# The count matrix of a graph kernel: loops and degrees through TensorE, masks on ScalarE, one-hots by fives, and the input turned between the blocks

## Chip, core and metric

One core of a Trainium2 chip runs the whole program. The metric is device time in microseconds (us), from the start of an execution to its end; lower is better. A measurement of this kernel tells two versions apart from about 0.5%.

## What is computed

Four graph layers run one after the other on 1250 nodes, 768 features and 20000 edges: a GAT with four heads, a GCN, a GAT of two layers and a GCN of two layers, each with a residual and a layer norm. All use one edge list with self-loops added:

```python
loops = jnp.arange(N, dtype=edge_index.dtype)
src = jnp.concatenate([edge_index[0], loops])
dst = jnp.concatenate([edge_index[1], loops])
...
e = jax.nn.leaky_relu(as_n[src] + ad_n[dst], NEG_SLOPE)
e_max = jax.lax.stop_gradient(jax.ops.segment_max(e, dst, num_segments=N))
...
deg = jax.ops.segment_sum(jnp.ones_like(dst, dtype=x.dtype), dst, num_segments=n)
```

The kernel never gathers by edge. In its first stage it builds the 1250 x 1250 matrix C of edge counts (how many edges lead from source to destination, loops included), and later stages multiply dense matrices by entries of C. The stage leaves three things: C transposed in HBM (`counts_dram`), a mask per destination and source that marks where C is zero, for the segment maximum (`masks_dram`), and each node's degree (`deg`, and from it `dinv`).

## The kernel before

Five engines run programs of their own, each in a fixed order, and wait for one another by semaphores. SP issues most DMAs from one queue. The stages follow one another in `program`: `graph` (the count matrix), `turn_input`, `head_scores`, then products and aggregations of the layers.

`graph` works in ten blocks of P = 125 destinations (`graph_blocks`; block b is even or odd, r is 0 or 1). The edges come sorted by destination, and a block's edges lie in 20 columns of 125 edges. For each column VectorE makes two one-hots: `oh_src` (125 edges x 1250 sources, L1107) and `oh_dst` (125 edges x 125 destinations, L1108), each with five slots. TensorE multiplies them in three pieces of 416 or 418 sources (L1535) and adds up in the PSUM banks 3r to 3r + 2. When the 20 columns are summed:

- ScalarE copies the sums to `ct` (L823), with two buffers, r.
- GpSimd adds the identity on the block's diagonal (the loops, L691) and writes the mask `m_out` (L695), which SP stores.
- VectorE sums each row of `ct` for the degrees (L1113), inside the next block.
- TensorE transposes `ct` in ten pieces (L1544), inside the next block, ScalarE copies them to `c_out` (L811), and SP stores that (L543).

`turn_input` comes behind all blocks: the input x, ten blocks of 125 nodes, is loaded to four slots of `ev` (the first four at the start of the program, the others as slots come free), transposed by TensorE (six pieces a block, L1575) and copied to `XT` by ScalarE (L834). Meanwhile VectorE is already in `head_scores`: 48 dot products of rows of the weights (L1179). From these and `XT` TensorE computes the attention scores (L1647).

Of the kernel before, what the change touches and what calls it, by code (L numbers as in the profile page):

```python
# [27 lines left out]
ALU = mybir.AluOpType  # L28
# [6 lines left out]
P = 125  # L35
# [13 lines left out]
NONE = -1e30  # L49

# [4 lines left out]
ECP = (EC + 2 * SLACK + 4) // 5 * 5  # L55
OH = 5
W1_PIECES = 3
# [21 lines left out]
assert NC2 % 2 == 1 and T % 2 == 0 and T % RING == 0 and WIN % OH == 0 and ECP % OH == 0  # L79
# [3 lines left out]
def build(nc, x, src, dst, L0_W1, L0_a1s, L0_a1d, L0_b1, L0_W2, L0_a2s, L0_a2d, L0_b2, L1_W, L1_b,  # L83
# [9 lines left out]
    with ExitStack() as ctx:  # L93
# [112 lines left out]
        oh_src = graph("oh_src", [P, OH, N], BF16)  # L206
        oh_dst = graph("oh_dst", [P, OH, P], BF16)
# [24 lines left out]
        ct_loop, ct_deg, ct_turned, c_ready = sem("ct_loop"), sem("ct_deg"), sem("ct_turned"), sem("c_ready")  # L232
# [5 lines left out]
        x_in = [sem(f"x_in{i}") for i in range(4)]  # L238
# [156 lines left out]
        def graph_blocks(eng, block):  # L395

            block(0, 0, False)
            with eng.Fori(0, T // 2 - 1) as i:
                block(2 * i + 1, 1, True)
                block(2 * i + 2, 0, True)  # L400
            block(T - 1, 1, True)
# [117 lines left out]
        def _(sp):  # L519
            sp.sem_inc(c_stored, 1)  # L520

            def load_x(t):
                sp.dma_start(ev[:P, t % 4, :], x_blocks[t]).then_inc(x_in[t % 4], 16)

            def graph():
# [6 lines left out]
                for j, a in enumerate((L0_a1s, L0_a1d)):  # L532
                    sp.dma_start(a1_row[:, j * HEADS:(j + 1) * HEADS, :].rearrange("p h f -> p (h f)"),
                                 a.rearrange("(a h) f -> a (h f)", a=1).broadcast_to([128, HEADS * HID])).then_inc(a1_in, 16)
                for k in range(ROWS):
                    sp.dma_start(w1_rows[:, k, :], L0_W1[k * 128:(k + 1) * 128, :]).then_inc(rows_in[k], 16)
                for t in range(4):
                    load_x(t)
                with sp.Fori(0, T) as b:
                    hold(sp, m_ready, b + 1)  # L540
                    sp.dma_start(masks_dram[ds(b, 1)].rearrange("b p n -> (b p) n"), m_out[:]).then_inc(m_stored, 16)
                    hold(sp, c_ready, b + 1 + 1)
                    sp.dma_start(C_T[:, :, ds(b * P, P)], c_out[:]).then_inc(c_stored, 16)  # L543

            def turn_input():
                for t in range(4, T):
                    sp.wait_ge(xt_ready, t - 4 + 3)
                    load_x(t)
# [115 lines left out]
        def _(pool):  # L664
# [4 lines left out]
            def graph():  # L669
                nc.gpsimd.memset(ident[:], 0.0).then_inc(graph_step, 1)  # L670
                nc.gpsimd.memset(ones[:], 1.0).then_inc(graph_step, 1)
                pool.wait_ge(graph_step, 2)
# [14 lines left out]

                def block(b, r, _):
                    hold(pool, ct_out, b + 1)
                    diagonal = ct[:, r, ds(b * P, P)]  # L690
                    nc.gpsimd.tensor_tensor(diagonal, diagonal, ident[:P, :P], ALU.add).then_inc(ct_loop, 1)  # L691
                    hold(pool, ct_loop, b + 1)
                    if not isinstance(b, int) or b:
                        hold(pool, m_stored, 16 * b)
                    nc.gpsimd.tensor_scalar(m_out[:], ct[:, r, :], 0.0, NONE, ALU.is_equal, ALU.mult).then_inc(m_ready, 1)  # L695

                graph_blocks(pool, block)
# [102 lines left out]
        def _(act):  # L800
            act.sem_inc(c_ready, 1)

            def graph():
# [11 lines left out]
                def block(b, r, later):  # L815
                    if later:
                        turned_out(b - 1, 1 - r)
                        act.wait_ge(m_ready, b)
                        act.wait_ge(ct_deg, b)
# [4 lines left out]
                    last.then_inc(ct_out, 1)  # L824

                graph_blocks(act, block)
                turned_out(T - 1, 1)
                act.wait_ge(ct_deg, T)
# [8 lines left out]

            def turn_input():
                with act.Fori(0, T // 2) as i:
                    for r in range(2):  # L840
                        turned(2 * i + r, 2 * i + r, r, 4)
# [207 lines left out]
            program(act, Stages(graph, turn_input, head_scores, product_sum, product, columns, across, along, fold))  # L1049

        @block.vector
        def _(dve):
# [9 lines left out]
            def graph():  # L1062
# [17 lines left out]
                dve.wait_ge(graph_const, 5)  # L1080
# [13 lines left out]
                for j, (sorted_, all_) in enumerate(((WIN // OH - 2, ECP // OH - 2), (PER, 0), (WIN, ECP))):  # L1094
# [4 lines left out]
                turns = dve.value_load(params[0:1, 1:2], min_val=WIN // OH - 2, max_val=ECP // OH - 2)  # L1099
# [3 lines left out]
                def one_hot(b, j, slot):  # L1103
                    col = ds(nc.s_assert_within(stride * b + j, 0, ECP - 1, skip_runtime_bounds_check_because=
                                              "stride, turns and count come as (PER, ., WIN) or (0, ., ECP)"), 1)
                    dve.wait_ge(oh_used, count * b + j + 1)
                    nc.vector.tensor_scalar(oh_src[:, slot, :], iota[:], src_col[:, col], None, ALU.is_equal)  # L1107
                    nc.vector.tensor_scalar(oh_dst[:, slot, :], iota[:, 0:P], dst_col[:, col], None,  # L1108
# [786 lines left out]
```

## Time and profile before

| | |
|---|---|
| timed, median of 3 runs (lowest to highest) | 2312.23 us (2305.11 to 2313.48) |
| span of the profiled execution, first to last instruction | 2302.2 us |
| time around the span (no separate time of the profiled execution is recorded; against the median) | 10.0 us |
| busy share of the span: TensorE, VectorE, ScalarE, GpSimd | 81%, 63%, 32%, 22% |
| VectorE's one-hots of sources and destinations (L1107, L1108), 200 each | 112.9 and 89.9 us |
| TensorE's multiplications of them (L1535), 600 | 136.0 us busy, and 48.0 us idle before them |
| GpSimd's masks (L695), 10 | 45.1 us |

The span holds ten blocks that take up its first tenth; a busy share over the whole says nothing about them. They are read from the timeline: what stands in a block, who waits for whom, and what overlaps.

### The profile page before, as it was taken

Reading aid. Unit: us, or ns where it says so; the run is one execution under the profiler, and the core shown is the slowest. Engines: PE = TensorE matmul, PEld = TensorE weight load, DVE = VectorE, ACT = ScalarE, POOL = GpSimd, SP = SyncE. Lnnn points to the kernel's source line nnn. Section 1 sums busy time; section 2 is a strip of 40 time slices with the busy share of each in tenths; the row PEclk is TensorE's granted clock in tenths of the full one; section 3 lists DMA queues with packets and bytes.
Section 4 is the critical chain, followed back from the end, with each engine's and each line's share of the span. In section 5 each row is a group of like instructions: output and inputs, shape, how many; then the busy total and the mean of one; then the engine's idle time right before and its main releaser. Section 6 shows DMA issues by size and latency. Waiting matters only on the chain. (4 is left out here: it accounts for less than half of the span.)

```text
span 2302.2 us, 32863 instructions
## 1 busy us (share of the span) xinstructions
PE 1870.2 (81%) x9334; PEld 1686.4 (73%) x9334; DVE 1457.6 (63%) x2554; ACT 740.0 (32%) x1394; POOL 516.2 (22%) x387
## 2 busy tenths in 40 slices
PE   6775777877886788778928888999789988899995
PEld 4553466866786678767928888869687988899985
DVE  8998459754975596569557745644862477433344
ACT  0112234423442343235324432222431244333221
POOL 3221104221422141224143111210520021010012
PEclk9987798989898989888969999999899999999998
DMA  6113221241134113311433231322100222211023
GB/s 233 35 33 77 77 70 49 66 100 42 44 77 83 49 38 79 79 54 37 102 111 92 78 95 32 113 67 77 50 24 11 83 77 78 66 35 39 26 73 97
DMA packets 107104, 158.15 MB, mean 69 GB/s; under 512 B 46553, under 2 KB 69213, under 8 KB 105985
## 3 DMA queue, kind: packets, MB, share of 16 engines
q1 hardware_dynamic: 96801, 119.59, 16.9%
q0 software_dynamic: 10208, 37.43, 7.7%
q8 instruction: 42, 0.69, 0.1%
q14 instruction: 53, 0.43, 0.1%
HBM read 115.42 MB, written 41.58 MB: 68 GB/s over the span
## 5 line engine op out<-in xcount | busy, mean ns | idle before, releaser
L1763 PE MATMUL ps<-p_hi,h_hi 125*128 125x418 f32 x840 | 305.6, 392 | 134.3 <-DVE p_lo L1352 49.6
L1708 PE MATMUL ps<-w_hi,ys_hi 128*125 128x384 f32 (+1 forms) x840 | 305.1, 363 | 27.9 <-ACT ys_hi L896 13.0
L1708 PE MATMUL ps<-w_lo,ys_hi 128*125 128x384 f32 (+1 forms) x840 | 302.6, 360 | 0.0
L1708 PE MATMUL ps<-w_hi,ys_lo 128*125 128x384 f32 (+1 forms) x840 | 301.6, 359 | 0.0
L1763 PE MATMUL ps<-p_hi,h_lo 125*128 125x418 f32 x840 | 291.1, 376 | 0.0
L1763 PEld LDWEIGHTS ps<-p_hi,h_hi 125*128 125x128 f32 x840 | 172.9, 206 | 159.1 <-DVE p_lo L1352 53.1
L1826 PE MATMUL ps<-h_hi,p_hi 125*125 125x384 f32 (+1 forms) x800 | 206.2, 361 | 61.0 <-DVE p_lo L1352 52.2
L1763 PE MATMUL ps<-p_lo,h_hi 125*128 125x418 f32 x660 | 251.3, 381 | 0.0
L966 ACT ACTIVATE tb<-tb,s 125x418 f32<-125x418 f32 (+1 forms) x250 | 144.7, 587 | 240.7 <-DVE tb L1338 240.3
L1345 DVE SCALAR_TENSOR_TENSOR tb<-tb,c_in 125x418 f32<-125x418 f32 (+1 forms) x250 | 187.6, 750 | 47.1 <-ACT tb L966 36.6
L748 POOL TENSOR_TENSOR acc<-acc,tb 125x418 f32<-125x418 f32 x135 | 163.5, 1211 | 195.8 <-DVE tb L1345 192.5
L1826 PEld LDWEIGHTS ps<-h_hi,p_hi 125*125 125x125 f32 x800 | 148.9, 198 | 77.1 <-DVE p_lo L1352 42.7
L1338 DVE SCALAR_TENSOR_TENSOR tb<-x_row,s,y_row 125x418 f32<-125x418 f32 (+3 forms) x250 | 179.2, 724 | 31.4 <-ACT y_row L888 16.0
L1826 PE MATMUL ps<-h_lo,p_hi 125*125 125x384 f32 (+1 forms) x800 | 198.8, 351 | 0.0
L1708 PEld LDWEIGHTS ps<-w_hi,ys_hi 128*125 128x125 f32 x840 | 159.1, 189 | 45.3 <-issue 17.1
L1763 PEld LDWEIGHTS ps<-p_hi,h_lo 125*128 125x128 f32 x840 | 172.7, 206 | 4.5
L1535 PE MATMUL ps<-oh_src,oh_dst 125*125 125x416 bf16 (+1 forms) x600 | 136.0, 386 | 48.0 <-DVE oh_dst L1108 47.4
L1286 DVE SCALAR_TENSOR_TENSOR h_lo<-ps,h_hi 125x512 f32 (+3 forms) x60 | 46.8, 780 | 193.2 <-ACT h_hi L917 192.4
L1708 PEld LDWEIGHTS ps<-w_hi,ys_lo 128*125 128x125 f32 x840 | 159.0, 189 | 11.9
L1708 PEld LDWEIGHTS ps<-w_lo,ys_hi 128*125 128x125 f32 x840 | 159.2, 189 | 10.9
L977 ACT ACTIVATE p_hi<-tb 125x418 fp32r<-125x418 f32 (+1 forms) x250 | 122.4, 490 | 126.9 <-DVE tb L1345 80.2
L1352 DVE TENSOR_TENSOR p_lo<-tb,p_hi 125x418 fp32r<-125x418 f32 (+1 forms) x250 | 144.5, 578 | 23.6 <-ACT p_hi L977 21.9
(158 smaller groups left out, 3266.0 us busy)
## 6 DMA issues: line engine op xcount, KB each, us to landing
c_in<-counts_dram SPq DMA_DIRECT2D x180, 102.1 KB
mask_in<-masks_dram SPq DMA_DIRECT2D x60, 305.2 KB
ws<-in_L_gnn_W_dram SPq DMA_DIRECT2D x46, 384.0 KB, 3.4
heads_dram<-add POOLq DMA_DIRECT2D x40, 375.0 KB, 4.8
c_in<-counts_dram SPq DMA_DIRECT2D x200, 61.0 KB
y_dram<-ev POOLq DMA_DIRECT2D x30, 375.0 KB, 4.5
ev<-y_dram SPq DMA_DIRECT2D x30, 375.0 KB
ev<-in_x_dram SPq DMA_DIRECT2D x20, 375.0 KB
```

The source lines that it names most:

```text
L748: nc.gpsimd.tensor_tensor(acc[:], acc[:], tb[:, s % RING, :], ALU.add).then_inc(acc_done, 1)
L966: nc.scalar.activation(tb[:, s % RING, 0:width], tb[:, s % RING, 0:width], ACT.Exp, bias=s02[:, s:s + 1]).then_inc(e_ready, 1)
L977: nc.scalar.activation(p_hi[:, s % RING, 0:width], tile, ACT.Copy).then_inc(p_high, 1)
L1286: nc.vector.scalar_tensor_tensor(out=h_block(h_lo, width, t), in0=ps_block(product_bank(r, beside == "rows"), width), scalar=1.0 if scale ...
L1338: nc.vector.scalar_tensor_tensor(out=tb[:, s % RING, 0:width], in0=x_row[:P, ds(off, width)], scalar=s08[:, s:s + 1], in1=y_row[:, ds(off, ...
L1345: nc.vector.scalar_tensor_tensor(out=tb[:, s % RING, 0:width], in0=tb[:, s % RING, 0:width], scalar=1.0, in1=c_in[:, s % RING, 0:width], o ...
L1352: nc.vector.tensor_tensor(p_lo[:, s % RING, 0:width], tile[:, s % RING, 0:width], p_hi[:, s % RING, 0:width].bitcast(F32), ALU.subtract).t ...
L1535: last = pe.matmul(ps[:P, 3 * r + k, 0:w], oh_dst[:, slot, :], oh_src[:, slot, o:o + w], start=start, stop=stop)
L1708: last = pe.matmul(ps[:P, product_bank(r, with_rows) + j, 0:bw], (ys_hi, ys_lo)[a][:, r, k, :], w[b][:, o:o + bw], start=(k == 0 and m == ...
L1763: last = pe.matmul(ps[:, first_bank(fb, c) + f, 0:TW], h_view((h_hi, h_lo)[a], width)[:, s, f * 128:(f + 1) * 128], (p_hi, p_lo)[b][:, s % ...
L1826: last = pe.matmul(ps[:P, bank + 2 * r + j, 0:w], (p_hi, p_lo)[a][:, s % RING, r * P:(r + 1) * P], h_view((h_hi, h_lo)[b], D)[:, s, j * HA ...
```

## The change

Five edits are made together in the stage `graph`:

1. The loops are added on TensorE: a band `loops` of 125 x 2377 that holds a shifted identity is multiplied in three more matmuls at the end of a block. GpSimd has no part in the blocks any more; it builds the band at the start.
2. `oh_src` gets two columns of ones, so that the last piece of the sums holds the degree; ScalarE copies one column of it (plus 1 for the loop). VectorE's reduction goes.
3. The mask is a ScalarE activation, Relu of 1e30 - 1e30 C, which is 1e30 or 0, and the maximum later subtracts it (it added -1e30 or 0).
4. Destination one-hots are made five columns at a time, in ten slots; the loop runs over ten columns.
5. The stage `turn_input` moves into the blocks. TensorE transposes input block b in block b, behind the transposes of block b - 1, ScalarE copies it, and SP loads it into one of two slots.

```diff
             def load_x(t):
-                sp.dma_start(ev[:P, t % 4, :], x_blocks[t]).then_inc(x_in[t % 4], 16)
+                sp.dma_start(ev[:P, t % 2, :], x_blocks[t]).then_inc(x_in[t % 2], 16)
...
+                for t in range(2):
+                    load_x(t)
                 for k in range(ROWS):
                     sp.dma_start(w1_rows[:, k, :], L0_W1[k * 128:(k + 1) * 128, :]).then_inc(rows_in[k], 16)
-                for t in range(4):
-                    load_x(t)
-                with sp.Fori(0, T) as b:
-                    hold(sp, m_ready, b + 1)
...
+                for b in range(T):
+                    if b >= 2:
+                        sp.wait_ge(xt_ready, b - 2 + 3)
+                        load_x(b)
+                    sp.wait_ge(m_ready, b + 1)
+                    sp.dma_start(masks_dram[b], m_out[:]).then_inc(m_stored, 16)
+                    sp.wait_ge(c_ready, b + 1 + 1)
+                    sp.dma_start(C_T[:, :, b * P:(b + 1) * P], c_out[:]).then_inc(c_stored, 16)
...
+                nc.gpsimd.memset(loops[:], 0.0).then_inc(graph_step, 1)
...
+                nc.gpsimd.affine_select(out=loops[:], in_=loops[:], compare_op=ALU.not_equal, fill=1.0, base=SHIFT,
+                                        pattern=[[-1, SHIFT + N + 2]], channel_multiplier=1).then_inc(graph_const, 1)
...
-                    nc.gpsimd.tensor_tensor(diagonal, diagonal, ident[:P, :P], ALU.add).then_inc(ct_loop, 1)
...
-                    nc.gpsimd.tensor_scalar(m_out[:], ct[:, r, :], 0.0, NONE, ALU.is_equal, ALU.mult).then_inc(m_ready, 1)
...
+                    turned(b, b, 0, 6)
                     act.wait_ge(ct_summed, b + 1)
+                    nc.scalar.activation(deg[:, ds(b, 1)], ps[:P, 3 * r + 2, TS:TS + 1], ACT.Copy, bias=1.0)
...
+                    nc.scalar.activation(m_out[:], ct[:, r, :], ACT.Relu, bias=far_col[:, 0:1], scale=NONE).then_inc(m_ready, 1)
...
-                    nc.vector.tensor_reduce(deg[:, ds(b, 1)], ct[:, r, :], AX.X, ALU.add).then_inc(ct_deg, 1)
...
+                        nc.vector.tensor_tensor(oh_dst[:, g * OH:(g + 1) * OH, :],
+                                                iota[:, 0:P].rearrange("p (k f) -> p k f", k=1).broadcast_to([P, OH, P]),
+                                                dst_col[:, cols].rearrange("p (k f) -> p k f", f=1).broadcast_to([P, OH, P]),
+                                                ALU.is_equal)
...
-                    for k in range(OH):
-                        add(b, r, k, k, k == 0, False)
-                    with pe.Fori(0, turns) as i:
...
+                    for k in range(TURN):
+                        add(b, r, k, k, k == 0)
                     if later:
                         turned(b - 1, 1 - r)
...
+                    hold(pe, x_in[r], 16 * (i + 1))
+                    pe.wait_ge(xt_ready, b + 2)
+                    turn(r, 0, 6)
+                    with pe.Fori(0, turns) as i_:
+                        for k in range(TURN):
+                            add(b, r, i_ * TURN + TURN + k, k, False)
+                    add_loops(b, r)
```

The order of two engines changes at places that matter below. On SP's queue, before, from the first loads of the input (`ev<-in_x_dram`) over the loop that stores masks and counts, ten turns of it, to the other six loads:

```order
L523 DMA ev<-in_x_dram 125x768 x4
L539 UNCONDITIONAL_BRANCH
L539 ISA
L541 ISA [waits m_ready]
L541 DMA masks_dram<-m_out 125x1250
L513 REGISTER_ALU
L543 ISA [waits c_ready]
L543 DMA counts_dram<-c_out 125x10x125
L539 REGISTER_ALU
L539 COMPARE_AND_BRANCH
L523 DMA ev<-in_x_dram 125x768 [waits xt_ready] x6
```

The same place in the changed kernel, where the loop is written out, from the first two loads to the stores of block 2:

```order
L528 DMA ev<-in_x_dram 125x768 x2
L543 DMA w_rows<-in_L_gnn_W_dram 128x2048 x4
L549 DMA masks_dram<-m_out 125x1250 [waits m_ready]
L551 DMA counts_dram<-c_out 125x10x125 [waits c_ready]
L549 DMA masks_dram<-m_out 125x1250 [waits m_ready]
L551 DMA counts_dram<-c_out 125x10x125 [waits c_ready]
L528 DMA ev<-in_x_dram 125x768 [waits xt_ready]
L549 DMA masks_dram<-m_out 125x1250 [waits m_ready]
L551 DMA counts_dram<-c_out 125x10x125 [waits c_ready]
```

The load of input block 2 has moved from behind all stores to directly behind the store of the counts of block 1, and each later load stands likewise behind the counts of the block before it.

On TensorE, before, in a block from the second on, where the transposes of the last block's counts (`ident,ct`) stand between the columns (`oh_src,oh_dst`), ahead of the last five:

```order
L1535 MATMUL ps<-oh_src,oh_dst 125x418 [waits oh_ready]
L1535 MATMUL ps<-oh_src,oh_dst 125x416 x2
L1553 REGISTER_ALU
L1553 COMPARE_AND_BRANCH
L1544 MATMUL ps<-ident,ct 125x125 [waits ct_loop]
L1544 MATMUL ps<-ident,ct 125x125 x9
L1532 ISA
L1535 MATMUL ps<-oh_src,oh_dst 125x418 [waits oh_ready]
```

The same place in the changed kernel, in the middle of a block's 20 columns:

```order
L1537 MATMUL ps<-oh_src,oh_dst 125x418
L1552 MATMUL ps<-ident,ct 125x125 [waits ct_out]
L1552 MATMUL ps<-ident,ct 125x125 x9
L518 ISA
L1564 REGISTER_ALU [waits x_in1]
L1584 MATMUL ps<-ident,ev 128x125 [waits xt_ready]
L1584 MATMUL ps<-ident,ev 128x125 x5
L1566 UNCONDITIONAL_BRANCH
L1566 ISA
L1537 MATMUL ps<-oh_src,oh_dst 125x418 [waits oh_ready]
```

Behind the transposes of the counts, TensorE now waits for the input block's load (`x_in0` or `x_in1`) and transposes it, and ten more columns stand behind that.

## Rows read from the trace of the kernel before

**Rows 1.** The page's head.

```profile
span 2302.2 us, 32863 instructions
```

**Rows 2.** Timeline of block 1: start us, us, engine, line, operation, count [idle before].

```profile
28.03 4.60 POOL L695 TENSOR_SCALAR m_out<-ct 125x1250 bf16<-125x1250 f32 x1 [0.22 <-POOL ct L691]
28.24 4.45 DVE L1108 TENSOR_SCALAR oh_dst<-iota,dst_col 125x125 bf16<-125x125 f16 x1
...
39.88 1.45 DVE L1113 TENSOR_REDUCE deg<-ct 125x1250 f32 x1
...
41.25 1.24 PEld L1544 LDWEIGHTS ps<-ident,ct 125*125 125x125 f32 x10
...
42.41 2.56 PEld L1535 LDWEIGHTS ps<-oh_src,oh_dst 125*125 125x125 bf16 x15
...
42.80 1.34 ACT L811 ACTIVATE c_out<-ps 125x500 int16<-125x500 f32 x3 [15.68 <-PE ps L1544]
...
44.38 0.29 SPq L543 DMA_DIRECT2D counts_dram<-c_out  x1
44.46 0.25 DVE L1126 TENSOR_SCALAR dst_col<-dst_col 125x165 f32<-125x165 f32 x1
45.13 0.55 DVE L1107 TENSOR_SCALAR oh_src<-iota,src_col 125x1250 bf16<-125x1250 f16 x1 [0.42 <-PE ps L1535]
45.48 1.34 ACT L823 ACTIVATE ct<-ps 125x418 f32<-125x418 f32 x3 [1.33 <-PEq L1561]
45.59 0.25 DVE L1108 TENSOR_SCALAR oh_dst<-iota,dst_col 125x125 bf16<-125x125 f16 x1
```

**Rows 3.** Timeline from the last block's sums to the first scores.

```profile
201.24 1.34 ACT L823 ACTIVATE ct<-ps 125x418 f32<-125x418 f32 x3 [1.50 <-PEq L1561]
...
209.65 0.69 DVE L1179 CUSTOM_DVE_ANT_0 r_row<-w_rows,a_row 128x512 bf16<-128x512 f32 x1
...
244.68 0.69 DVE L1179 CUSTOM_DVE_ANT_0 r_row<-w_rows,a_row 128x512 bf16<-128x512 f32 x1
...
249.70 0.85 PE L1647 MATMUL ps<-XT,wa 128*8 128x416 f32 x1 [1.20 <-ACT XT L834]
```

**Rows 4.** Groups by line: count, busy us, mean ns, idle before.

```profile
L1261 DVE TENSOR_TENSOR ys_lo<-XT,ys_hi 128x750 fp32r<-128x750 f32 x90 | 88.4, 988 | 27.9 <-ACT ys_hi L896 27.9
```

**Rows 5.** Timeline of DMA issues (SPq) and of instructions that waited for them.

```profile
199.97 0.27 SPq L543 DMA_DIRECT2D counts_dram<-c_out  x1
...
206.62 1.34 ACT L811 ACTIVATE c_out<-ps 125x500 int16<-125x500 f32 x3 [4.04 <-DMA counts_dram<-c_out]
...
208.72 0.27 SPq L543 DMA_DIRECT2D counts_dram<-c_out  x1
...
210.84 23.74 SPq L523 DMA_DIRECT2D ev<-in_x_dram  x6
...
224.80 1.51 PE L1575 MATMUL ps<-ident,ev 125*128 125x125 f32 x6 [11.76 <-DMA ev<-in_x_dram]
```

**Rows 6.** Stretches: engines' busy us; the last three columns are PEclk, DMA share, GB/s.

```profile
39.05:42.00 2.95, 2.95 (x21) 2.41 (x20) 2.95 (x8) 0.00 (x0) 0.00 (x0) 1.00 0.33 131
...
212.10:217.00 4.90, 0.83 (x6) 0.63 (x6) 4.58 (x14) 1.72 (x4) 0.61 (x1) 0.78 0.41 67
```

**Rows 7.** Stretches behind two of GpSimd's masks, with the same columns.

```profile
32.74:37.36 4.62, 4.62 (x14) 3.08 (x15) 4.28 (x15) 0.00 (x0) 0.00 (x0) 0.50 0.35 140
...
54.65:57.84 3.19, 3.19 (x10) 2.12 (x11) 3.19 (x11) 0.00 (x0) 0.00 (x0) 0.50 0.23 62
```

**Rows 8.** Timeline of the start: GpSimd's constants and VectorE up to the first one-hot.

```profile
1.82 0.73 POOL L675 MEMSET zeros<- 125x768 f32 x1
...
4.13 0.31 POOL L680 IOTA lim_i<- 125x192 int32 x1
...
5.95 0.85 DVE L1081 CAST iota<-iota_i 125x1250 f16<-125x1250 int32 x1
...
12.02 0.55 DVE L1107 TENSOR_SCALAR oh_src<-iota,src_col 125x1250 bf16<-125x1250 f16 x1 [2.44 <-issue]
```

More of the change, by code:

```diff
@@ L54 @@
 WIN = PER + 2 * SLACK
[L55 removed]
+TURN = 10
+ECP = -(-(EC + 2 * SLACK) // TURN) * TURN
 OH = 5
+SHIFT = N - P
 W1_PIECES = 3
@@ L236, in build @@
         held = sem("held")
-        x_in = [sem(f"x_in{i}") for i in range(4)]
+        x_in = [sem(f"x_in{i}") for i in range(2)]
         y_ready, y_turned, xt_ready = sem("y_ready"), sem("y_turned"), sem("xt_ready")
@@ L824, in block @@
                     last.then_inc(ct_out, 1)
+                    hold(act, ct_out, b + 1)
+                    if later:
+                        hold(act, m_stored, 16 * b)
+                    nc.scalar.activation(m_out[:], ct[:, r, :], ACT.Relu, bias=far_col[:, 0:1], scale=NONE).then_inc(m_ready, 1)
+                act.wait_ge(graph_const, 1)
                 graph_blocks(act, block)
                 turned_out(T - 1, 1)
-                act.wait_ge(ct_deg, T)
+                act.wait_ge(ct_out, T)
                 nc.scalar.activation(dinv[:], deg[:], ACT.Sqrt).then_inc(root, 1)
@@ L836, in turned @@
                 last.then_inc(xt_ready, 1)
[L838 to L841, printed above, removed]
             def piece(n, name, hd, k):
@@ L1047, in along, with none @@
                 rest()
-            program(act, Stages(graph, turn_input, head_scores, product_sum, product, columns, across, along, fold))
+            def none(*_):
+                pass
+            program(act, Stages(graph, none, head_scores, product_sum, product, columns, across, along, fold))
         @block.vector
@@ L1098, in graph @@
                 dve.wait_ge(par_ready, 1)
-                turns = dve.value_load(params[0:1, 1:2], min_val=WIN // OH - 2, max_val=ECP // OH - 2)
+                turns = dve.value_load(params[0:1, 1:2], min_val=WIN // TURN - 1, max_val=ECP // TURN - 1)
                 stride = dve.value_load(params[0:1, 2:3], min_val=0, max_val=PER)
                 count = dve.value_load(params[0:1, 3:4], min_val=WIN, max_val=ECP)
[L1103 to L1108, printed above, removed]
-                                            ALU.is_equal).then_inc(oh_ready, 1)
@@ L1111, in degrees @@
-                def degrees(b, r):
-                    hold(dve, ct_loop, b + 1)
-                    nc.vector.tensor_reduce(deg[:, ds(b, 1)], ct[:, r, :], AX.X, ALU.add).then_inc(ct_deg, 1)
-                def block(b, r, later):
-                    for k in range(OH):
-                        one_hot(b, k, k)
-                    with dve.Fori(0, turns) as i:
-                        for k in range(OH):
-                            one_hot(b, i * OH + OH + k, k)
-                    if later:
-                        degrees(b - 1, 1 - r)
-                    for k in range(OH):
-                        one_hot(b, turns * OH + OH + k, k)
+                why = "stride, turns and count come as (PER, ., WIN) or (0, ., ECP)"
@@ L1125, in block @@
+                def block(b, r, later, _):
+                    one_hots(b, 0)
+                    with dve.Fori(0, turns) as i:
+                        one_hots(b, i * TURN + TURN)
                     dve.wait_ge(oh_ready, count * b + count + 1)
@@ L1580, in turn_input @@
                 pe.wait_ge(c_ready, T + 1)
-                for t in range(T):
-                    pe.wait_ge(x_in[t % 4], 16 * (t // 4 + 1))
-                    pe.wait_ge(xt_ready, t + 1)
-                    if t == 1:
-                        pe.wait_ge(low_ready, 1)
-                    turn(t % 4, t % 2, 4)
+                pe.wait_ge(low_ready, 1)
             def banks_free(n):
```

90 lines of the change are left out of this document (44 added, 46 removed).

## The prediction

> **What bounds the kernel now.** The execution that was profiled spans 2302.2 us [rows 1]; the timed runs have a median of 2312.2, so some 10.0 us lie around the span. The change touches the first stage alone (up to about 250 us), whose engines run a fixed order per block of 125 destinations, so I read the timeline of one block first. In block 1, VectorE makes one-hots, TensorE multiplies them and waits for VectorE, ScalarE empties the sums. Two things are to be seen there [rows 2]. First, the mask that GpSimd computes (4.60 us from 28.03) coincides with a destination one-hot that takes 4.45 us instead of 0.25: VectorE is held while GpSimd runs, and TensorE with it. Second, VectorE spends 1.45 us on the degree reduction. The block's sums are taken up by ScalarE at 45.48, those of block 9 at 201.24 [rows 2, 3], so a block lasts (201.24 - 45.48) / 8 = 19.47 us. VectorE's own one-hots need 20 x 0.62 = 12.4 of them (0.46 from a source one-hot to its destination one-hot [rows 2], and about 0.16 to the next).
>
> After the blocks VectorE runs 48 dot products, from 209.65 to 245.37, and TensorE begins the scores at 249.70, since it waits for the last turned piece of the input [rows 3]. So of the stage in which the input is turned, only 4.3 us stand on the path; the rest lies under VectorE's dot products.
>
> **Removed.** The 4.45 us hold, the degree reduction of 1.45 and GpSimd's diagonal go from each block. Destination one-hots are made five at a time with 625 elements; the nearest row with two inputs read from SBUF took 988 ns for 750 [rows 4], hence about 0.82 us, or 0.75 from one start to the next. That is 0.15 per column against 0.16 now: no gain. If nothing else happened, VectorE would need 20 x 0.46 + 4 x 0.75 = 12.2 us and 0.67 for the shift of dst_col (44.46 to 45.13 [rows 2]), 12.9 in all, and TensorE 20 x 0.53 for the columns (weights for 15 matmuls in 2.56 us from 42.41 [rows 2], three to a column), 0.53 for the loops, 1.15 for ten transposes (41.25 to 42.41) and some 0.7 for the six of the input: 12.9 too. A block of about 13.4 would result.
>
> **Moved, and what it costs.** The new order on SP's queue is the point. The load of input block b (b from 2 on) stands directly behind the store of the counts of block b-1. That store waits for ScalarE's copy of the transposed counts, and these are transposed by TensorE in the middle of block b. Directly behind those transposes, TensorE waits for input block b. So the load is issued only when its consumer already stands waiting, and ten more columns of one-hots are queued behind the waiting instruction; VectorE gets five columns ahead and then waits too. I price the wait from the end of the ten transposes. From there to the issue of the store: 42.41 to 44.38, 1.97 us [rows 2]. From its issue to its landing: 199.97 to 206.62, where ScalarE was released by it, 6.65 us [rows 5]. The load moves nothing until the store has passed: in the stage before, a store of counts was issued at 208.72 and the loads from 210.84 on [rows 5], and from 212.1 to 217.0 only 67 GB/s x 4.9 us = 328 kB were moved [rows 6], which is that store (312.5 kB); the first of those loads released TensorE at 224.80, after a wait of 11.76 us. An input block alone moves at 131 GB/s [rows 6], 384 kB / 131 = 2.93 us. The wait is 1.97 + 6.65 + 2.93 = 11.55 us. Bounds: 10.5, when the landing of the store overlaps the load, and 12.5.
>
> What is late next: TensorE's clock. After the 4 us holds of now, the granted clock is 0.50 (1.2 GHz) for 4.62 us from 32.74 and for 3.19 us from 54.65 [rows 7]. I take 4 us at the low level after each wait. The Trainium skill, TensorE: Matmul & The Clock Gate, section HAM oscillation, describes a kernel that waits for a DMA in every tile and starts each tile at the low clock, with matmuls too short to bring it back. By that rule the sum would be the third rival's.
>
> A block from the second on, from one release to the next, thus takes:
> - six transposes of the input at the low level, 1.5 us (224.80 [rows 5]);
> - ten columns and the loops: 2.5 us of the low level hold 2.5 columns at 1.0 (14 matmuls in 4.62 us [rows 7], three to a column), the other 7.5 and the loops take 8.5 x 0.53 = 4.5: 7.0 us;
> - the next ten columns, paced by VectorE: it finishes the old block five columns, 2.65 us, ahead of TensorE, then needs 0.67 + 10 x 0.46 + 2 x 0.75 = 6.77, so its last column comes 4.1 after TensorE's end, and TensorE needs 0.6 more for it: 4.8 us;
> - ten transposes 1.15 and the wait 11.55.
>
> Together 26.0 us against 19.47, over the eight blocks 2 to 9: 8 x 6.53 = +52.2 us.
>
> The other terms:
> - Start. GpSimd now fills and selects a band of 2377 elements in two passes before the constants that VectorE waits for. At 0.73 us per 768 elements [rows 8] that is 2 x 2.26 = 4.5 us. GpSimd is done at 4.44 and VectorE comes to the constants at 5.95 [rows 8], so 1.5 is covered, and with the small fills the first one-hot moves from 12.02 to about 15.2. Bounds +1 (a fill of 2-byte elements at twice the rate) and +4.
> - Blocks 0 and 1 have their input loaded early (it is now issued ahead of the 4 MB of weight rows, which come some 6 us later and are not read before the dot products) and lose the hold. Block 0 ends near 28.6 (15.2 + 12.2 + 1.2), block 1 13.7 later, at 42.3, against 45.48 now: -3.2 with the start included.
> - Mask on ScalarE: 1250 elements, as much as the three copies of 1.34 us [rows 2]. It follows the copy of the sums, while TensorE is in its next ten columns, so it is hidden: ScalarE has 1.34 + 1.34 + 1.34 and the two input copies, some 5 us, to do in a block. The rows do not show ScalarE reading SBUF beside these one-hots. The upper bound is that it holds VectorE as GpSimd does, 1.34 x 10 = 13 us; the lower is nothing, which I take, since VectorE is idle for most of each wait and could make part of it good. SBUF — State Buffer, section SBUF: two separate sides, of the Trainium skill has GpSimd alone share a port with VectorE; by it the sum has nothing here.
> - Tail. From the last sums to the dot products 8.41 us now, of which ScalarE waits 4.04 for a store [rows 3, 5]. That store is older in the new order, but the mask stands in its place: -2 (bounds 0 and -4).
> - The scores no longer wait for a turned input: 249.70 - 245.5 = -4.2.
>
> **Sum.** +52.2 - 3.2 - 2 - 4.2 = +42.8. The span becomes 2345 us, the time 2355.
>
> **Rivals.**
> - *The load does not queue behind the store.* Then it is issued some 0.5 us after the store. Of the store's 6.65 us 4.9 move data, so 1.75 are a fixed part, and the load lands 0.5 + 1.75 + 2.93 = 5.2 after the store's issue. The wait is 7.2, 4.35 less in eight blocks: 2355 - 35 = 2320, the same as before. For it: a queue may serve transfers side by side. Against it: the stretch in which nothing but the store moved [rows 6].
> - *The input is there in time, so that blocks shrink to 13.4* (the change does what its words say). 8 x (13.4 - 19.47) = -48.6, -3.2, -2, -4.2: -58, 2254 us, faster. It decides at one place, SP's queue: as soon as the wait in each block falls under 11.55 - 6.53 = 5.0 us the blocks are not slower than now. For it: both slots of the input are free a block earlier. Against it: the order of the queue, and 1.97 us alone pass before the store is issued.
> - *TensorE stays at 1.2 GHz after each wait.* If only for the ten columns and the loops: 11 x 1.0 in place of 7.0, +4 x 8 = 32 us, 2387. For it: the wait is nearly three times as long as the holds of now. Against it: back-to-back matmuls followed each hold, and the clock came back in 3.2 to 4.6 us.
>
> **How the numbers follow.** Forecast 0.76, of 2335 to 2378 by the bounds of its terms (the wait +-1 us in eight blocks, the low level +-1.5 us, start, mask and tail). Load beside the store 0.08 (2320). Input in time 0.04 (2254). Low clock throughout the second half 0.08 (2387). The remaining 0.04 is slower still. The range, 2330 to 2390, leaves out the first two rivals and the rest. Under 0.5% (11.6 us) a measurement of this kernel can't tell a change from none: faster 0.05, the same 0.10, slower 0.85.
>
> **What would show it.** In the trace after: TensorE idle for 10.5 to 12.5 us before the input transposes of each of blocks 2 to 9, released by the input load; the load's issue directly behind that of the store of counts, some 2 us after the ten transposes; blocks of 26 us; no one-hot above 1 us on VectorE; the first one-hot near 15; the dot products' start near 256 and the scores directly behind their end. I am wrong if the input's wait is short or missing, if the transfers overlap, or if VectorE's grouped one-hots take far more than 0.8 us, since the first ten columns of a block are paced by them.

## The result, and the profile after

| | before | after |
|---|---|---|
| median of 4 runs each, us (lowest to highest) | 2312.86 (2305.11 to 2322.79) | 2357.9 (2354.97 to 2369.92) |
| ratio, with its 95% interval | | 1.0205 (1.0166 to 1.0245) |
| span of the profiled execution, us | 2302.2 | 2356.1 |
| own time of the profiled execution, us | not recorded | 2357.85 |
| a block, mean of blocks 2 to 9, us | 19.47 | 27.08 |
| first scores at, us | 249.70 | 303.14 |

The change makes the kernel about 2% slower (1.7 to 2.5% by the interval). The loss is made in the blocks, and after the first scores nothing more is lost: the offset is 303.14 - 249.70 = 53.4 us there and 53.9 at the end of the span.

The timeline of the changed kernel in blocks 2 and 3 (start, duration, engine, line, operation, count, idle time before it and its releaser) answers to [rows 2, 5]:

```profile
span 2356.1 us, 32427 instructions
...
71.36 1.33 ACT L822 ACTIVATE ct<-ps 125x418 f32<-125x418 f32 x3
72.84 0.81 DVE L1112 TENSOR_TENSOR oh_dst<-iota,dst_col 125x625 bf16<-125x625 f16 x1
72.97 1.34 ACT L827 ACTIVATE m_out<-ct,far_col 125x1250 bf16<-125x1250 f32 x1 [0.27 <-ACT ct L822]
...
73.56 2.37 DVE L1121 TENSOR_SCALAR oh_src<-iota,src_col 125x1250 bf16<-125x1250 f16 x5
...
76.89 1.25 PE L1552 MATMUL ps<-ident,ct 125*125 125x125 f32 x10
78.27 1.34 ACT L810 ACTIVATE c_out<-ps 125x500 int16<-125x500 f32 x3 [3.96 <-PE ps L1552]
79.63 0.28 SPq L551 DMA_DIRECT2D counts_dram<-c_out  x1
79.95 3.37 SPq L528 DMA_DIRECT2D ev<-in_x_dram  x1
89.40 1.51 PE L1584 MATMUL ps<-ident,ev 125*128 125x125 f32 x6 [11.26 <-DMA ev<-in_x_dram]
...
92.11 0.81 DVE L1112 TENSOR_TENSOR oh_dst<-iota,dst_col 125x625 bf16<-125x625 f16 x1 [13.18 <-PE ps L1537]
...
98.34 1.33 ACT L822 ACTIVATE ct<-ps 125x418 f32<-125x418 f32 x3
```

Read it from the ten transposes at 76.89. ScalarE copies them, SP stores them at 79.63 and issues the input load behind that, at 79.95. TensorE has waited since 78.14 for this load, 11.26 us, and VectorE, five columns ahead, stands for 13.18. The rest of the block follows only then. In the hold's place, on the other hand, there is nothing left: five source one-hots that run beside ScalarE's mask (72.97) take 2.37 us, 0.47 each, and no one-hot of a source takes more than 0.56 in any block.

The granted clock of that block, by stretches (engines' busy us with counts; the last three columns are PEclk, DMA share and GB/s), answers to [rows 7]:

```profile
78.14:89.40 11.26, 0.00 (x0) 0.00 (x1) 0.79 (x2) 1.34 (x3) 0.00 (x0) 0.73 0.27 65
...
81.50:86.00 4.50, 0.00 (x0) 0.00 (x0) 0.00 (x0) 0.00 (x0) 0.00 (x0) 0.70 0.41 69
86.50:89.20 2.70, 0.00 (x0) 0.00 (x0) 0.00 (x0) 0.00 (x0) 0.00 (x0) 0.50 0.24 96
...
89.40:93.50 4.10, 4.10 (x15) 3.15 (x16) 1.39 (x3) 0.86 (x2) 0.00 (x0) 0.50 0.00 0
93.50:98.34 4.84, 4.84 (x28) 3.72 (x27) 4.20 (x9) 0.06 (x1) 0.00 (x0) 0.99 0.00 0
```

Within the wait, 69 GB/s are moved up to 86.00, the pace of a store of counts alone [rows 6], and a faster transfer, the load, only behind that (119 GB/s from 85.63 to 88.63). After the wait TensorE works 4.10 us at 0.50 (1.2 GHz), 15 matmuls, and then at full clock, 28 matmuls in 4.84. Over blocks 2 to 9 the stretch at the low level lasts 3.5 to 5.8 us from the release, 4.9 in the mean.

The start of block 0, and the end of the stage, which answers to [rows 3]:

```profile
14.57 0.81 DVE L1112 TENSOR_TENSOR oh_dst<-iota,dst_col 125x625 bf16<-125x625 f16 x1 [2.35 <-issue]
15.29 2.37 DVE L1121 TENSOR_SCALAR oh_src<-iota,src_col 125x1250 bf16<-125x1250 f16 x5
...
15.89 8.47 PE L1537 MATMUL ps<-oh_src,oh_dst 125*125 125x418 bf16 x30 [4.58 <-DVE oh_src L1121]
...
24.84 5.51 PE L1537 MATMUL ps<-oh_src,oh_dst 125*125 125x418 bf16 x30
...
261.27 1.33 ACT L822 ACTIVATE ct<-ps 125x418 f32<-125x418 f32 x3
...
267.08 0.69 DVE L1180 CUSTOM_DVE_ANT_0 r_row<-w_rows,a_row 128x512 bf16<-128x512 f32 x1
...
303.14 1.55 PE L1651 MATMUL ps<-XT,wa 128*8 128x416 f32 x2 [39.01 <-issue]
```

In block 0 the first thirty matmuls take 8.47 us, the next thirty 5.51. The dot products start 5.81 us after the last sums (8.41 before), and the scores begin directly behind them, where TensorE waited 4.3 us for the input before.

### The profile page after: what moved, and what is told of

Read it like the earlier page. It is cut to its first block and busy times, and to the rows that moved or that the text cites. A ratio compares the mean times of both kernels' runs of the same rounds, so it can differ in the third digit from the quotient of the medians.

```text
span 2356.1 us, 32427 instructions
## 1 busy us (share of the span) xinstructions
PE 1867.5 (79%) x9364; PEld 1690.9 (72%) x9364; DVE 1399.6 (59%) x2384; ACT 754.3 (32%) x1414; POOL 463.5 (20%) x371
## 5 line engine op out<-in xcount | busy, mean ns | idle before, releaser
L1712 PE MATMUL ps<-w_hi,ys_hi 128*125 128x384 f32 (+1 forms) x840 | 304.0, 362 | 30.0 <-ACT ys_hi L895 15.7
L1628 PE MATMUL ps<-w_hi,ys_hi 128*125 128x384 f32 (+1 forms) x320 | 115.6, 361 | 54.4 <-issue 45.9
```

The source lines that it names most:

```text
L1628: last = pe.matmul(ps[:P, 4 + 2 * r + j, 0:w], (ys_hi, ys_lo)[a][:, r, k, :], w2[b][:, k, o:o + w], start=(k == 0 and m == 0), stop=(k == ...
L1712: last = pe.matmul(ps[:P, product_bank(r, with_rows) + j, 0:bw], (ys_hi, ys_lo)[a][:, r, k, :], w[b][:, o:o + bw], start=(k == 0 and m == ...
```

## The experiments

Twelve runs were made, of eleven kernels and in three groups, each group beside runs of the kernel before on its own chip. The executions differ in what comes after the stage: from the first scores to the end of the span the profiled ones took between 2045.7 and 2065.2 us, whatever the kernel. The stage itself repeats: of one kernel profiled twice (input apart, below) the scores began at 190.44 and 190.63. So beside each ratio stands where the first scores begin, which shows the stage alone.

| kernel | median, us | ratio to before | block, us | first scores, us |
|---|---|---|---|---|
| changed kernel | 2357.9 | 1.0205 (1.0166 to 1.0245) | 27.08 | 303.14 |
| load one block ahead | 2252.29 | 0.9737 (0.9708 to 0.9765) | 13.79 | 196.62 |
| load ahead of the store | 2330.24 | 1.0058 (1.0036 to 1.0080) | 23.20 | 271.19 |
| load on a queue of its own | 2348.26 | 1.0161 (1.0144 to 1.0178) | 23.85 | 291.01 |
| input apart | 2247.54 | 0.9711 (0.9691 to 0.9732) | 12.94 | 190.44 |
| input apart, again | 2250.77 | 0.9732 (0.9712 to 0.9752) | 12.94 | 190.63 |
| TensorE kept busy in the wait | 2354.87 | 1.0176 (1.0148 to 1.0204) | 24.90 | 294.88 |
| mask alone | 2271.19 | 0.9803 (0.9783 to 0.9823) | 14.91 | 205.63 |
| singles, load ahead | 2255.7 | 0.9749 (0.9729 to 0.9769) | 13.93 | 197.32 |
| singles, input apart | 2252.68 | 0.9747 (0.9730 to 0.9764) | 13.38 | 193.57 |
| band by VectorE, input apart | 2254.64 | 0.9744 (0.9718 to 0.9771) | 12.94 | 191.72 |
| band by VectorE, load ahead | 2256.08 | 0.9754 (0.9737 to 0.9771) | 13.58 | 197.33 |
| band late, input apart | 2253.17 | 0.9732 (0.9714 to 0.9750) | 13.62 | 193.63 |

### The load issued one block ahead

```diff
-                    if b >= 2:
-                        sp.wait_ge(xt_ready, b - 2 + 3)
-                        load_x(b)
+                    if 1 <= b < T - 1:
+                        sp.wait_ge(xt_ready, b - 1 + 3)
+                        load_x(b + 1)
```

> Only SP's queue is changed: the load of input block b+1 stands where the load of block b stood, one block ahead of its use. If the wait comes from the load's place in the queue, the wait of 11.3 us in blocks 2 to 9 goes, with the low clock behind it, and blocks of 27.1 us become 13.4 to 14: 8 x 13.3 = 106 us less, about 2250 us. If the blocks are long because of the work added to TensorE (loops, transposes of the input) or because ScalarE's mask holds VectorE, they stay over 20 us and the kernel over 2300.

The timeline of one block of this kernel:

```profile
78.88 1.25 PE L1552 MATMUL ps<-ident,ct 125*125 125x125 f32 x10
79.97 0.80 PE L1584 MATMUL ps<-ident,ev 125*128 125x125 f32 x6
...
81.61 0.28 SPq L551 DMA_DIRECT2D counts_dram<-c_out  x1
81.93 3.38 SPq L528 DMA_DIRECT2D ev<-in_x_dram  x1
```

The place in the queue is the same, behind a store of counts (81.93), but the load is that of the next block. The turn of the input (79.97) follows the transposes without a wait, the mean block shrinks from 27.08 to 13.79 us and no stretch at the low clock is left in the blocks. Only block 2 still waits for its load, 1.48 us. Which block the load serves is worth 13.3 us a block, and decides the sign of the whole change.

### The load ahead of the store, at the same moment

```diff
                     sp.wait_ge(c_ready, b + 1 + 1)
+                    if 1 <= b < T - 1:
+                        sp.wait_ge(xt_ready, b - 1 + 3)
+                        load_x(b + 1)
                     sp.dma_start(C_T[:, :, b * P:(b + 1) * P], c_out[:]).then_inc(c_stored, 16)
```

The loads at the top of the loop are gone; the load still waits until the counts are copied.

> Only SP's queue is changed: the load is issued at the same moment as in the changed kernel, but ahead of the store of counts instead of behind it. If the load queues behind the store, the wait of 11.3 us falls by the store's transfer, to 6.5 to 7, and blocks to 22 to 22.5: 8 x 4.7 = 38 us less, about 2320 us. If the queue serves both side by side, the wait and the time (2358) stay as they are.

```profile
74.75 0.27 SPq L528 DMA_DIRECT2D ev<-in_x_dram  x1
75.06 0.35 SPq L551 DMA_DIRECT2D counts_dram<-c_out  x1
...
80.78 1.51 PE L1584 MATMUL ps<-ident,ev 125*128 125x125 f32 x6 [7.51 <-DMA ev<-in_x_dram]
```

Only the order of two issues 0.3 us apart is turned round, and TensorE's wait falls from 11.26 to 7.51 us, the block by 3.9. So the store's transfer stood ahead of the load, as forecast. The wait is still longer than the expected 6.5 to 7: the load takes 6.0 us from its issue to its turn. It is slow to start, with 54 GB/s from 75.75 to 77.75 and 123 in the next two us; why, no run here shows.

### The load on a queue of its own

```diff
+                for b in range(1, T - 1):
+                    pool.wait_ge(c_ready, b + 2)
+                    pool.wait_ge(xt_ready, b + 2)
+                    pool.dma_start(ev[:P, (b + 1) % 2, :], x_blocks[b + 1]).then_inc(x_in[(b + 1) % 2], 16)
```

GpSimd issues all ten loads, the first two behind its own first stores; SP issues none.

> The changed kernel with the input loads on a queue of GpSimd's, each issued once the counts of the block before it are copied, so at about the moment of the store and beside it, not behind it. Theory (the load is late because it stands behind the store in one queue): the load lands 7 to 8.5 us after the ten transposes, blocks of about 23 us, 1.006 of before (2328), as when it was issued ahead of the store on the same queue. Rival (the store and the load share the same engines, whatever the queue, so the load waits all the same): a wait of 10.5 us or more, blocks of 26 to 27, 2350 us or more.

```profile
90.51 0.28 SPq L546 DMA_DIRECT2D counts_dram<-c_out  x1
90.78 0.53 POOL L697 DMA_DIRECT2D ev<-in_x_dram  x1 [23.48 <-ACT c_out L811]
97.56 1.51 PE L1585 MATMUL ps<-ident,ev 125*128 125x125 f32 x6 [8.54 <-DMA ev<-in_x_dram]
```

Issued a little after the store, but not behind it in one queue, the load releases TensorE after 8.54 us in this block and 8.32 in the mean of blocks 2 to 9 (8.09 to 8.54): 2.9 less than on SP's queue (11.26 in the mean), 0.9 more than when it goes first (7.44). The blocks answer to it, 23.85. The time does not reach the expected 2328 for another reason, which I had not seen: the loads of blocks 0 and 1 now come late as well (the input of block 0 is turned at 36.64 instead of 24.21), and block 0 ends 14 us later, at 45.06. By the Trainium skill, page DMA: Bandwidth & Descriptors, section Queues, rings and completion order, each DMA engine takes the descriptors of one queue in their order and alternates between queues packet by packet. The three mean waits, 11.26 behind the store, 8.32 beside it and 7.44 ahead of it, agree, and so do the rates: one after the other in one queue (69 GB/s, then 119), together on two (153 GB/s from 92.50 to 95.50). The section Issuing engines are not separate DMA queues of the same page of the Trainium skill expects a second issuer to save the time of issuing alone; here the measured 2.9 us decide.

### The input in a stage of its own, the other four edits kept

```diff
-                    hold(pe, x_in[r], 16 * (i + 1))
-                    pe.wait_ge(xt_ready, b + 2)
-                    turn(r, 0, 6)
...
+                for t in range(T):
+                    pe.wait_ge(x_in[t % 4], 16 * (t // 4 + 1))
+                    pe.wait_ge(xt_ready, t + 1)
+                    if t == 1:
+                        pe.wait_ge(low_ready, 1)
+                    turn(t % 4, t % 2, 4)
```

ScalarE's copies, SP's loads and the four slots go back likewise.

> The input is turned in a stage of its own again, with four slots, as in the kernel before; the other four edits stay. If the late load is the whole loss, blocks take 13 to 13.5 us, and the scores wait some 4 us for the turned input as before: about 2252 us. If one of the other four edits costs time as well, blocks stay over 15 us and the kernel over 2270.

> The kernel with the input in its own stage, the other four edits kept, a second time, beside its variants. Expected: 0.971 of before as at first, 2247 us, blocks of 12.94 us.

Measured 0.9711 and 0.9732, blocks of 12.94 us twice. The scores wait 2.1 us for the last piece of the input (dot products until 188.34, scores at 190.44), and yet they begin 6 us earlier than with the load one block ahead: the turned input costs a block 0.85 us in the mean (13.79 - 12.94), some 7 us in eight blocks, which under the dot products it does not cost. In blocks 3 to 9 it is 0.64 (13.60 against 12.96), beside a turn of 0.80 us on TensorE; block 2, with its wait, takes 2.3 us more. So edit 5, even without its wait, is worth nothing here; that the two kernels' intervals overlap says that the timed runs alone do not show it.

### TensorE kept busy in the wait

```diff
+                    pe.wait_ge(xt_ready, b + 2)
+                    if later:
+                        for _ in range(55):
+                            pe.matmul(ps[:P, 6, 0:TS], loops[:, SHIFT:SHIFT + P], loops[:, 0:TS], start=True, stop=True)
                     hold(pe, x_in[r], 16 * (i + 1))
-                    pe.wait_ge(xt_ready, b + 2)
```

The 55 matmuls add nothing to any result.

> In the changed kernel TensorE multiplies 55 matmuls of 416 columns into an unused bank between the transposes of the counts and the wait for the input block (blocks 1 to 9), about 9.8 us at full clock, so that it is busy while the load is under way. If the low clock behind the wait costs about 2.5 us a block, it stays at 2.4 GHz, blocks 2 to 9 fall from 27.1 to about 24.6, and block 1, which did not wait, takes 9.8 more: 2358 - 20 + 10 = 2348. If the clock costs nothing, blocks stay at 27 and the time is 2368.

```profile
85.60 9.83 PE L1566 MATMUL ps<-loops 125*125 125x416 bf16 x55
...
96.92 0.83 PE L1587 MATMUL ps<-ident,ev 125*128 125x125 f32 x6 [1.48 <-DMA ev<-in_x_dram]
...
85.77:96.92 11.15, 9.67 (x56) 7.24 (x54) 0.78 (x2) 1.34 (x3) 0.00 (x0) 1.00 0.27 63
96.92:103.82 6.90, 6.90 (x41) 5.27 (x42) 4.95 (x10) 0.93 (x4) 0.00 (x0) 1.00 0.00 0
```

The wait for the load is as long as before (11.15 us from the transposes to the turn), the clock stays at 1.00, and the half of the block behind it takes 6.90 us. Blocks of 24.90 instead of 27.08: the low clock costs 2.2 us of each. In block 1, where there was nothing to wait for, the filler itself adds 9.7 us. So the first scores come only 8.3 us earlier (294.88 against 303.14), and the timed runs, 1.0176 and 1.0205 with intervals that overlap, cannot tell the two kernels apart.

### The mask on ScalarE, alone

The kernel before, with edit 3 and nothing else:

```diff
-                    nc.gpsimd.tensor_scalar(m_out[:], ct[:, r, :], 0.0, NONE, ALU.is_equal, ALU.mult).then_inc(m_ready, 1)
...
+                    nc.scalar.activation(m_out[:], ct[:, r, :], ACT.Relu, bias=far_col[:, 0:1], scale=NONE).then_inc(m_ready, 1)
```

> The kernel before with one edit, the mask as a ScalarE activation (GpSimd still adds the diagonal). If VectorE was held because GpSimd made the mask, and ScalarE does not hold it, blocks fall from 19.47 by 4.2 to about 15.3 us, and with the check of the degrees behind the last block some 44 us are gained: about 2270 us. If the hold comes from VectorE's own instruction or from any other engine that reads the sums, blocks stay near 19.5.

```profile
58.48 0.56 POOL L694 TENSOR_TENSOR ct<-ct,ident 125x125 f32 x1 [14.62 <-ACT ct L821]
58.63 0.45 DVE L1110 TENSOR_SCALAR oh_dst<-iota,dst_col 125x125 bf16<-125x125 f16 x1
...
59.30 1.34 ACT L826 ACTIVATE m_out<-ct,far_col 125x1250 bf16<-125x1250 f32 x1 [1.08 <-POOL ct L694]
59.46 0.25 DVE L1110 TENSOR_SCALAR oh_dst<-iota,dst_col 125x125 bf16<-125x125 f16 x1
```

The block falls from 19.47 to 14.91 us, by 4.56. The hold cost 4.2 of a block (4.45 instead of 0.25 [rows 2]), and the source one-hot directly behind it some 0.5 more (1.02 us from 31.99, 0.55 elsewhere), so the two agree within 0.2 us. The time falls to 0.9803. What is left of GpSimd, its diagonal, holds one destination one-hot for 0.45 instead of 0.25, and beside ScalarE's mask the next one takes its 0.25. Most of what the five edits can give comes from this one: 4.56 of the 6.53 us by which blocks are shorter with the input apart.

### One destination one-hot per column

```diff
-                        nc.vector.tensor_tensor(oh_dst[:, g * OH:(g + 1) * OH, :],
-                                                iota[:, 0:P].rearrange("p (k f) -> p k f", k=1).broadcast_to([P, OH, P]),
-                                                dst_col[:, cols].rearrange("p (k f) -> p k f", f=1).broadcast_to([P, OH, P]),
-                                                ALU.is_equal)
...
+                            nc.vector.tensor_scalar(oh_dst[:, g * OH + k, :], iota[:, 0:P], dst_col[:, col], None, ALU.is_equal
```

> The version with the input in a stage of its own (2247.5 us, blocks of 12.94), with a destination one-hot for each column again instead of five at a time. By the rows a column then costs VectorE 0.62 us instead of 0.61: blocks of 13.1 and no difference that can be measured, 2249 us. If the grouping carries a part of the gain, blocks grow by over 0.5 us and the time by over 5.

The kernel that ran under this expectation is the one with the load one block ahead and the input turned in the blocks; that is what it is compared with, whatever base the text above names. Blocks of 13.93 against 13.79 us, 0.9749 against 0.9737. All of that lies in block 2, which waits 2.56 us for its input load instead of 1.48; blocks 3 to 9 take 13.61 and 13.60. On the kernel with the input apart it was run in the third group:

> The input is turned in a stage of its own again, and each column has a destination one-hot of its own (0.16 us from start to start) in place of five in one instruction of 0.75. Theory (grouping is worth nothing: 0.15 against 0.16 us a column): blocks of 12.9 to 13.1 us, as with the grouped ones (12.94), and a time that can't be told from that of the same kernel with groups beside it. Rival (groups pay or cost): blocks over 13.4 or under 12.5, the time moved by 5 us or more.

13.38 against 12.94 us, 0.9747 against 0.9732, with scores at 193.57 against 190.63. The size of 13.38 lies between what the two theories said, but half of the difference is not the one-hots'. Block 2 takes 14.44 us against 12.77, since ScalarE waits there 6.54 us for the store of the first mask, against 4.99. Blocks 3 to 9 take 13.23 against 12.96: the groups are worth some 0.3 us a block, and too little for the timed runs to tell.

### The band of the loops out of the start's way

VectorE fills the band first, and GpSimd selects behind its other constants; once with the input apart, once with the load ahead (the fill alone is shown):

```diff
-                nc.gpsimd.memset(loops[:], 0.0).then_inc(graph_step, 1)
...
+                nc.vector.memset(loops[:], 0.0).then_inc(band_zero, 1)
```

> The version with the input in a stage of its own (2247.5 us), with the band filled by VectorE before it has other work and selected by GpSimd behind the constants that VectorE waits for. If the band delays the first one-hot (15.6 us against 12.0 in the kernel before), the first one-hot comes at 12.5 to 13 and the whole ends 2 to 3 us earlier, about 2245 us; else it stays at 15.6.

> As e7_const, but with the input turned inside the blocks and loaded a block ahead, so that the two differ in the place of the turning alone. If turning inside the blocks costs TensorE's time (blocks of 13.8 against 12.9) and gives back only the wait in front of the scores, it ends 3 to 6 us later than e7_const, about 2250 us. If the turning is free inside the blocks it ends 2 to 4 us earlier.

Neither gained. The first source one-hot came at 15.96 and 17.67 us, against 15.62 with the band where the change has it. GpSimd and VectorE at the start of the first of the two:

```profile
2.56 2.04 DVE L1073 MEMSET loops<- 125x2377 bf16 x1 [2.56 <-issue]
...
4.74 2.18 POOL L690 TENSOR_SCALAR_AFFINE_SELECT loops<-loops 125x2377 bf16<-125x2377 bf16 x1 [0.44 <-DVE loops L1073]
...
5.29 1.91 DVE L1079 CAST e_flt<-e_int 80x500 f32<-80x500 int32 x1
```

The fill stands ahead of the conversion of the edges, and the conversion then takes 1.91 us, where it took 0.42 with the input apart: it runs beside GpSimd's select (4.74 to 6.92) and ends just behind it, at 7.20, so by the rows it is held. SBUF — State Buffer, section SBUF: two separate sides, of the Trainium skill says that GpSimd and some forms of VectorE's work lock a shared pair of ports for a whole instruction, and that among the engines this pair alone causes contention; the 1.91 here, and the 0.25 beside ScalarE's mask above, agree. In the second kernel the start was later still because VectorE's first one-hot stood 4.15 us, not 2.4, behind the parameters; why was not tried. Of its own question it decides that turning in the blocks is not free: blocks of 13.58 against 12.94 us, and scores 5.6 us later, of which 1.7 are the later start. The timed runs, 2256.08 and 2254.64, do not tell the two apart.

The third version takes the fill to ScalarE and the select to the 2.4 us in which VectorE waits for its parameters:

```diff
+                for o in range(0, SHIFT + N + 2, D):
+                    w = min(D, SHIFT + N + 2 - o)
+                    last = nc.scalar.activation(loops[:, o:o + w], zeros[:P, 0:w], ACT.Copy)
+                last.then_inc(band_zero, 1)
...
+                pool.wait_ge(par_ready, 1)
```

> The input in its own stage, and the band of the loops filled by ScalarE (idle then) and selected by GpSimd only once VectorE has computed its parameters and waits 2.4 us to read them. Theory (the start is late because GpSimd's two passes over the band stand ahead of VectorE's constants): the first source one-hot at 12.0 to 12.8 instead of 15.6, about 3 us less than the kernel with the input apart, too little to tell in the time. Rival (the select holds VectorE wherever it stands): first source one-hot at 14 or later.

```profile
10.95 2.18 POOL L691 TENSOR_SCALAR_AFFINE_SELECT loops<-loops 125x2377 bf16<-125x2377 bf16 x1 [6.64 <-DVE params L1105]
12.93 0.84 DVE L1118 TENSOR_TENSOR oh_dst<-iota,dst_col 125x625 bf16<-125x625 f16 x1 [2.20 <-issue]
...
50.63 1.34 ACT L827 ACTIVATE m_out<-ct,far_col 125x1250 bf16<-125x1250 f32 x1 [7.92 <-DMA masks_dram<-m_out]
...
55.66 1.34 ACT L811 ACTIVATE c_out<-ps 125x500 int16<-125x500 f32 x3 [3.70 <-DMA counts_dram<-c_out]
...
57.29 8.40 PE L1543 MATMUL ps<-oh_src,oh_dst 125*125 125x418 bf16 x30 [3.33 <-ACT c_out L811]
```

The select fits into that gap, and the first source one-hot comes at 13.70, 1.9 us earlier; the edges arrived 1.25 us later in this execution, which is the rest up to the expected 12 to 12.8. But the 2.0 us by which block 1 ends earlier (sums at 41.37 instead of 43.36) are more than lost in blocks 2 and 3, and the scores begin 3.0 us later (193.63 instead of 190.63). ScalarE waits there 7.92 us for the store of the first mask and 3.70 for that of the counts, each of which has one buffer, and TensorE stands 3.33 us at 57.29 behind the copy, then works at the low clock (0.50 up to 60.0): block 2 takes 15.55 us instead of 12.77, block 3 15.93 instead of 13.25. With the start as it was, ScalarE waited 4.99 for the same mask. The store of that mask was issued at 30.83 here and at 34.16 there, and yet the wait for it ends at 50.63 and 49.68. It stands in SP's queue behind the weight rows and four input blocks, and the 130 and 128 GB/s that are moved from 36 to 46 us are the pace of an input block [rows 6]; this is read from the rows and was not tried by itself. So the blocks are no longer paced by one-hots at this place but by stores in SP's queue, and an earlier start only comes sooner to that wait.

## Why the prediction came out as it did, step by step

**The order of the queue decides: right.** The wait was 11.26 us a block (11.04 to 11.38), against 11.55; from the store's issue to the turn 9.77, against 9.58 for store and load; from the transposes to the store 1.49, against 1.97. That the load's place behind the store and behind the counts makes the loss is shown by the kernels with the load one block ahead (no wait from block 3 on, blocks of 13.79), ahead of the store (7.51) and on its own queue (8.32 in the mean). The rival with the input in time (2254, blocks of 13.4) measured 2252.29 and 13.79 once the load was issued a block earlier; the rival without queueing (2320, a wait of 7.2) has its nearest kernels in the load ahead of the store, 2330 and 7.51, and on its own queue, 8.32.

**The block, 26.0 predicted, 27.08 measured: the steps "I take 4 us at the low level after each wait" and "the next ten columns, paced by VectorE" failed in their size.** The low level lasted 4.9 us in the mean. From release to sums it took 9.29 us, where 1.5 + 7.0 = 8.5 was said: some 0.45 of that by the longer stretch (0.9 us at half the pace), the rest by the loops (0.69 us instead of 0.53) and the hand-over to ScalarE; from the sums to the next transposes it took 5.28 instead of 4.8. VectorE cannot set that pace alone, since TensorE needs 10 x 0.53 = 5.3 for ten columns by the prediction's own price, a bound that its sum left out (the thirty matmuls from 71.17 took 5.88). The transposes took 1.25 instead of 1.15, and the wait was 0.29 shorter. Over eight blocks that is 8 x 7.61 = +60.9 us in place of +52.2. The filled wait shows that the clock alone costs 2.2 us a block. The third rival, the low clock for the whole half, did not come: the matmuls brought the clock back in the middle of it. On this point the rule of the Trainium skill, page TensorE: Matmul & The Clock Gate, section HAM oscillation, as weighed in the prediction, came half true: each block did begin at the low clock, and the trace's 93.50 shows it recover.

**Blocks 0 and 1, -3.2 predicted, -0.8 measured: the step "Block 0 ends near 28.6 (15.2 + 12.2 + 1.2)" failed.** The first one-hot was right (15.29), but I let VectorE pace block 0. TensorE did: its first thirty matmuls took 8.47 us, 3.0 more than the next thirty, and block 0 ended at 31.0. TensorE started from idle in the kernel before too, but there it had the slack of VectorE's 0.62 a column. The clock column stands at 1.00 in both stretches, though the first twelve matmuls take 0.37 us each, as do eight in block 4 that are recorded at 0.50 (2.99 us from 117.23). This is read from the rows and was not tried by itself, so why TensorE was slow there stays open.

**The small terms: right.** Grouped one-hots take 0.80 to 0.82 us (0.82 predicted), and groups are nearly worthless. ScalarE's mask holds nobody. The tail gave -2.6 (-2 predicted), the scores -4.0 (-4.2).

**The step "some 10.0 us lie around the span" failed.** The profiled execution of the changed kernel took 2357.85 us with a span of 2356.1, so 1.75 lie around it; in the seven executions of before timed beside the first experiments it was 1.7 to 1.8. The 10 us were the difference between a short execution and the median: what comes after the stage varies by 20 us. So the sum +42.8 should have been +53.5 (60.9 - 0.8 - 2.6 - 4.0), the span 2345 was 11 us too low, the addition of 10.0 was 8 too high, and the time of 2355 lies 3 us from the median because the two cancel. That closeness is luck; the mechanism and the size of the wait are not.

## What to carry to other kernels

Where a queue serves its transfers in order, look for a load that stands behind a store whose data the load's own consumer has still to make, and issue such a load one turn earlier: here that was worth 13.3 us a block and turned +2.0% into -2.6%. When a hold or a wait goes away, follow the buffers that have a single slot to the next wait before counting on more. Work that lies almost wholly under another engine's chain, as the turning of the input did, gains nothing by being moved into a loop in which its engine is the bound.

## What the runs showed of the hardware that was not expected

- Two transfers issued 0.3 us apart on one queue differ by 3.75 us in when the input is there, by their order alone (11.26 against 7.51); on a queue of its own the load lies between (8.32 in the mean).
- An input block moves at 131 GB/s with a DMA share of 0.33 [rows 6], which is about five of the 16 engines (an estimate, 16 x 0.33). While the weight rows, of 128 partitions each instead of 125, and GpSimd's stores are under way, from 16 to 28 us in the changed kernel, the share is 1.02 and 423 GB/s are moved. That the number of partitions decides this no run here shows.
- The clock after a wait of some 11 us came back after 3.5 us in one block and after 5.8 in another with the same work; with matmuls in the wait it was recorded at 1.00 throughout.
- The part of the program behind this stage took 2045.7 to 2065.2 us in fourteen profiled executions, between which nothing differs there but the sign of the mask, while the scores of one kernel profiled twice began within 0.2 us. Changes in an early stage are better compared at its end than by one execution's span.
